# A macaron block on one core: four transpositions moved from TensorE to DMAs between SBUF tiles, side work moved to GpSimd, pieces reordered

**Trace summary.** The page is one execution under the profiler, slowest core; times in us unless marked ns, Lnnn a source line. Parts: engine busy times, 40 slices in busy tenths (PEclk is TensorE's granted clock), DMA queues, the critical chain, the costliest instruction groups (busy, mean ns, idle before and its releaser), DMA issues.

```text
span 3749.0 us, 100987 instructions
## 1 busy us (share of the span) xinstructions
PE 3279.6 (87%) x34852; PEld 2127.6 (57%) x34852; DVE 3160.0 (84%) x7634; ACT 2855.8 (76%) x4147; POOL 1937.8 (52%) x3099
## 2 busy tenths in 40 slices
PE   0578999999999998999999999999989999999875
PEld 0345566666556665666556665666656666566543
DVE  6467988888889888899888888999889999888764
ACT  2356888888888887888888887888878888887652
POOL 2433555555555555555545555555545555555334
PEclk9689999999999999999999999999999999999987
DMA  1011111111011111110111111011111110111100
GB/s 40 6 35 35 37 40 36 35 35 40 28 39 40 40 34 34 37 40 29 38 41 38 34 36 36 29 38 41 40 34 35 37 40 29 37 40 36 36 8 10
DMA packets 128512, 128.68 MB, mean 34 GB/s; under 512 B 26976, under 2 KB 111328, under 8 KB 127968
## 3 DMA queue, kind: packets, MB, share of 16 engines
q1 hardware_dynamic: 127968, 121.79, 10.2%
HBM read 70.32 MB, written 50.33 MB: 32 GB/s over the span
## 4 chain that ended last, share of the span: by engine, by line
PE 66%; DVE 16%; issue 7%; ACT 5%; POOL 2%; SPq 2%; DMA 1%; DVEq 0%; ACTq 0%; POOLq 0%
PE s L593 19%; PE mix L765 13%; PE mix L593 8%; PE pv_bank L693 7%; PE s L624 4%; PE s L607 4%; DVE s_max L1049 4%; ACT probs L839 3%; PE trb L660 3%; DVE h L1059 2%; PE pv_bank L701 1%; DVE h_lift L1077 1%; PE tra L670 1%; PE s L630 1%; DVE h_scale L1110 1%
## 5 line engine op out<-in xcount | busy, mean ns | idle before, releaser
L839 ACT ACTIVATE probs<-s,cst 128x1024 f32<-128x1024 f32 (+1 forms) x768 | 743.2, 968 | 299.8 <-PE s L630 296.2
L1049 DVE TENSOR_REDUCE s_max<-s 128x2 f32<-128x1024 f32 (+3 forms) x1024 | 815.5, 817 | 97.4 <-PE s L613 91.3
L765 PE MATMUL mix<-wd_p,hz 128*128 128x256 f16 (+1 forms) x4608 | 601.5, 282 | 11.7 <-issue 4.9
L593 PE MATMUL s<-wg_p,hz 128*128 128x352 f16 x3072 | 555.4, 318 | 42.3 <-ACT probs L839 37.9
L552 POOL TENSOR_TENSOR h_scaled<-h,h_rec 128x704 f32<-128x704 f32 x256 | 354.6, 1385 | 415.3 <-DVE h_mul_lo L1115 415.3
L593 PE MATMUL s<-wu_p,hz 128*128 128x352 f16 x3072 | 509.9, 316 | 15.8 <-DVE s_max L1049 14.8
L765 PEld LDWEIGHTS mix<-wd_p,hz 128*128 128x128 f16 (+1 forms) x4608 | 423.8, 100 | 139.6 <-issue 64.6
L518 POOL TENSOR_TENSOR z_parts<-z_q,z_mul_hi 128x256 f16<-128x256 f16 x256 | 159.0, 621 | 648.6 <-DVE z_q L1071 648.6
L624 PE MATMUL s<-q_rows,k_rows 50*128 50x512 f16 (+3 forms) x2048 | 322.7, 303 | 117.8 <-ACT probs L839 94.3
L607 PE MATMUL s<-k_rows,q_rows 48*128 48x512 f16 (+3 forms) x2048 | 346.6, 307 | 86.1 <-issue 39.2
L593 PEld LDWEIGHTS s<-wu_p,hz 128*128 128x128 f16 x3072 | 295.1, 99 | 202.1 <-DVE s_max L1049 35.6
(11 more groups left out here) (165 smaller groups left out, 7509.2 us busy)
## 6 DMA issues: line engine op xcount, KB each, us to landing
q_rows<-bounce SPq DMA_DIRECT2D x384, 64.0 KB, 2.3
k_rows<-bounce SPq DMA_DIRECT2D x384, 64.0 KB, 2.3
x_in<-in_L_attn_x_dram SPq DMA_DIRECT2D x128, 128.0 KB, 2.0
bounce<-q_parts SPq DMA_DIRECT2D x64, 256.0 KB, 2.0
bounce<-k_parts SPq DMA_DIRECT2D x64, 256.0 KB, 2.1
out_dram<-y_out SPq DMA_DIRECT2D x128, 128.0 KB, 1.7
q_rows<-m_hi SPq DMA_DIRECT2D x512, 1.0 KB
q_rows<-m_lo SPq DMA_DIRECT2D x512, 1.0 KB
```

The costliest lines, as they stand in the source:

```text
L593: last = pe.matmul(out_ap, lhs(c, a, k), rhs(c, b, k), start=(c == 0 and n == 0), stop=(c == chunks - 1 and n == 2))
L765: last = pe.matmul(mix[:, 0:D], hz[0:f_rows[c], st.s % 2, 2 * c + a, :], wd_p[0:f_rows[c], c, b, :], start=(c == 0 and p == 0), stop=(c == ...
L839: act.activation(probs[:, p % 4, :, first:first + wide], s2[:, :, 0:wide], ACT.Exp, scale=score_mul).then_inc(exp_done, 1)
L1049: last = dve.tensor_reduce(s_max[:, n % 2, :].rearrange("p (a i) -> p a i", i=TILES)[:, :, i], s1[:, :, at:at + (i + 1) * P], X_AXIS, ALU.max)
```

**Starting point.**

| | before |
|---|---|
| time, median of 3 | 3760.8 us |
| the profiled execution: time, span | 3750.76 us, 3749.0 us |
| granted TensorE clock, mean | 0.968 |
| PE busy | 3279.6 us (87%) |
| VectorE (DVE) busy | 3160.0 us (84%) |
| ScalarE (ACT) busy | 2855.8 us (76%) |
| GpSimd (POOL) busy | 1937.8 us (52%) |
| DMA, mean rate | 34 GB/s |
| chain that ended last | PE 66%, DVE 16%, issue 7%, ACT 5%, POOL 2% |

**Task.**

```python
def fp4_quant_dequant(x):           # blocks of 16 along the last dim
    scale = jnp.maximum(jnp.max(jnp.abs(xb), axis=-1, keepdims=True) / 6.0, 1e-12)
    idx = jnp.searchsorted(_MID, jnp.abs(xb / scale))
    return _GRID[idx] * jnp.sign(xb) * scale
def ffn(x):
    h = silu(fp4_linear(x, w_gate)) * fp4_linear(x, w_up)
    return fp4_linear(h, w_down)
def attention(x):                    # 16 heads of 16, causal, softmax
    ...
    return out @ W_o
x = x + 0.5 * ffn(layernorm(x))
x = x + attention(layernorm(x))
x = x + 0.5 * ffn(layernorm(x))
```

**Modification.** The float16 halves of z and h, and now also of za and o, are turned by DMAs from SBUF to SBUF with `transpose=True`, issued by SyncE; the TensorE transposes and the ScalarE copies out of PSUM go. For za and o, ScalarE takes the high half of the not yet turned tile (`a_high`, `o_high`), and GpSimd the low half. The row maxima m are copied out of PSUM once (`m_raw`), and their low half and the small factors of z and h are made on GpSimd in place of VectorE. The spreading of Q and K takes 2 DMAs where it took 6 (with one more DMA into DRAM before), the maxima 2 where there were 4. The down-projection gets a PSUM bank of its own in place of `mix`. The order of pieces and the offsets between the engines' steps are new on every engine.

```diff
-    LAGS = {"A": 0, "Z": 1, "B": 2, "T": 3, "C": 3, "P": 4, "D": 4, "R": 5, "E": 6}
+    LAGS = {"A": 0, "Z": 1, "B": 2, "T": 2, "C": 3, "P": 4, "D": 4, "R": 5, "E": 6, "X": 5}
...
+        down_bank, down_full, down_free = tra, tra_full, tra_free
...
# SyncE
             def send(st, half, a):
...
-                    sp.dma_start(bounce[a, half], (q_parts, k_parts)[a][:, :, :]).then_inc(bounced[a][half], 16)
+                    parts, extra = (q_parts, k_parts)[a], 2 * a
+                    sp.dma_start(bounce[a, half, 1 - a:3 - a].rearrange("r p t -> p r t"), parts[:, :, :]).then_inc(bounced[a][half], 16)
+                    sp.dma_start(bounce[a, half, extra], parts[:, 0, :]).then_inc(bounced[a][half], 16)
             def spread(st, half, a):
...
-                    for r, part in enumerate(((0, 0, 1), (0, 1, 0))[a]):
-                        for c in range(2):
-                            at = 64 * c + DH * r
-                            sp.dma_start((q_rows, k_rows)[a][at:at + DH, 4 * half:4 * half + 4, :],
-                                         bounce[a, half].rearrange("(h c d) l t -> l c d h t", c=2, d=DH)[part, c]).then_inc(stacked[a][half], 16)
+                    for c in range(2):
+                        sp.dma_start((q_rows, k_rows)[a][64 * c:64 * c + K1, 4 * half:4 * half + 4, :],
+                                     bounce[a, half].rearrange("r (c d h) t -> c r d (h t)", c=2, d=DH)[c]).then_inc(stacked[a][half], 16)
             def rows(st):
...
                     for r, m in ((K1, m_hi), (K1 + 1, m_lo)):
-                        for a in range(2):
-                            sp.dma_start(q_rows[64 * a + r:64 * a + r + 1, p, :].rearrange("o (i t) -> o i t", t=P),
-                                         m[TILES * a:TILES * (a + 1), :]).then_inc(m_rows, 16)
+                        sp.dma_start(q_rows[r:64 + r + 1:64, p, :], m[:, :]).then_inc(m_rows, 16)
+            def turn_z(st):
...
+                    sp.wait_ge(z_ready, ((st.n("T") + 1) * 2).value)
+                    sp.sem_inc(passed, 1)
+                    sp.dma_start(zT[:, n % 2, :, :], z_parts[:, n % 2, :, :].rearrange("q p d -> q (p d)"), transpose=True).then_inc(z_turned[n % 2], 16)
+            def turn_h(st):
...
+                    sp.wait_ge(h_ready, ((st.n("X") + 1) * 2).value)
+                    sp.sem_inc(passed, 1)
+                    sp.dma_start(hT[:, n % 2, :, :], h_parts[:, n % 2, :, :].rearrange("q p f -> q (p f)"), transpose=True).then_inc(h_turned[n % 2], 16)
+            def turn_a(st): ...
+                    sp.dma_start(aT[:, :, :, t * P:(t + 1) * P].rearrange("q p c t -> q (p c) t"),
+                                 za_parts[:, n % 2, :, :].rearrange("q p d -> q (p d)"), transpose=True).then_inc(a_turned[t], 16)
+            def turn_p(st): ...
+                    sp.dma_start(oT[:, n % 2, :, :, :].rearrange("q p c t -> q (p c) t"),
+                                 o_parts[:, b % 2, t, :, :].rearrange("q p d -> q (p d)"), transpose=True).then_inc(o_turned[n % 2], 16)
             def step(st):
-                send(st.back(2), 0, 0)
-                rows(st.back(1))
-                spread(st.back(3), 1, 0)
-                spread(st.back(2), 0, 0)
-                send(st.back(1), 0, 1)
-                spread(st.back(1), 0, 1)
-                io(st.back(2))
-                send(st.back(1), 1, 1)
-                send(st.back(1), 1, 0)
-                spread(st.back(1), 1, 1)
+                send(st.back(2), 1, 0)
+                spread(st.back(4), 1, 0)
+                send(st.back(2), 1, 1)
+                send(st.back(2), 0, 1)
+                spread(st.back(2), 0, 0)
+                spread(st.back(3), 1, 1)
+                spread(st.back(2), 0, 1)
+                turn_p(st.back(1))
+                turn_z(st.back(2))
+                turn_a(st.back(2))
+                io(st.back(2))
+                rows(st.back(1))
+                turn_h(st.back(1))
+                send(st.back(1), 0, 0)
# GpSimd
+            def z_factors(st): ...
+                    pool.tensor_tensor(z_mul_hi[:, g, :], z_scale[:, g, :], one.broadcast_to((P, D // BLOCK)), ALU.mult).then_inc(z_muls, 1)
+                    pool.tensor_tensor(z_mul_lo[:, g, :], z_scale[:, g, :], z_mul_hi[:, g, :], ALU.subtract).then_inc(z_muls, 1)
+            def h_factors(st): ...
+                    pool.tensor_tensor(h_mul[:, g, :], h_scale[:, n % 4, 0:NBLK], h_rec[:, g, NBLK:NBLK + 1].broadcast_to((P, NBLK)), ...
+                    pool.tensor_tensor(h_mul_hi[:, g, :], h_mul[:, g, :], one.broadcast_to((P, NBLK)), ALU.mult).then_inc(h_muls, 1)
+                    pool.tensor_tensor(h_mul_lo[:, g, :], h_mul[:, g, :], h_mul_hi[:, g, :], ALU.subtract).then_inc(h_muls, 1)
+            def m_low(st): ...
+                    pool.tensor_tensor(m_lo[:, :], m_raw[:, :], m_hi[:, :], ALU.subtract).then_inc(m_split, 1)
+            def a_low(st): ...
+                    pool.tensor_tensor(za_parts[:, g, 1, :], za[:, g, :], za_parts[:, g, 0, :], ALU.subtract).then_inc(a_split, 1)
+            def o_low(st): ...
+                    pool.tensor_tensor(o_parts[:, b % 2, :, 1, cols], o_tok[:, n % 2, :, :], o_parts[:, b % 2, :, 0, cols], ...
             def step(st):
-                h_rescale(st.back(1))
-                z_rescale(st.back(1))
-                z_root(st.back(1))
-                z_normal(st.back(1))
-                a_root(st.back(1))
-                h_normal(st)
+                h_normal(st.back(3))
+                h_factors(st.back(3))
+                z_root(st.back(4))
+                z_rescale(st.back(3))
+                a_low(st.back(4))
+                o_low(st.back(3))
+                a_root(st.back(3))
+                h_rescale(st.back(2))
+                z_factors(st.back(3))
+                m_low(st.back(2))
+                z_normal(st.back(3))
# TensorE: turn_h, turn_hz and turn_go are removed
             def down(st):
...
-                pe.wait_ge(trb_free, (st.n("trb", "E1") + 1).value)
-                pe.wait_ge(tra_free, (st.n("tra", "ET") + 1).value)
-                pe.wait_ge(mix_free, st.n("mix", "E").value)
+                pe.wait_ge(h_turned[st.number("E") % 2], ((st.n("E").share(2) + 1) * 16).value)
+                pe.wait_ge(down_free, st.n(down_group, "E").value)
...
             def step(st):
...
+                by_query(st.back(2), 0)
+                by_key(st.back(2), 1)
+                down(st.back(2))
+                qk(st.back(2), 0, 1)
+                by_key(st.back(2), 2)
+                by_query(st.back(2), 1)
+                qk(st.back(2), 1, 1)
+                qk(st.back(2), 1, 0)
+                qk(st.back(2), 0, 0)
+                gate(st.back(2), 0)
+                by_query(st.back(2), 2)
+                gate(st.back(2), 1)
+                project(st.back(1))
+                up(st.back(2), 0)
+                by_key(st.back(1), 0)
+                up(st.back(2), 1)
+                turn_o(st.back(1))
+                vee(st.back(1), 0)
+                vee(st.back(1), 1)
+                values(st.back(1))
+                turn_m(st.back(1))
# ScalarE: turned_h, turned_hz and go_high are removed
+                    act.activation(m_raw[:, :], trb[0:2 * TILES, 0:P], ACT.Copy, scale=-1.0 / 256).then_inc(trb_free, 1)
+                    act.wait_ge(trb_free, (st.n("trb", "M") + 1).value)
+                    act.activation(m_hi[:, :], m_raw[:, :], ACT.Copy).then_inc(m_top, 1)
+            def a_high(st): ...
+                    act.activation(za_parts[:, n % 2, 0, :], za[:, n % 2, :], ACT.Copy).then_inc(a_top, 1)
+            def o_high(st): ...
+                    act.activation(o_parts[:, b % 2, :, 0, 4 * DH * k:4 * DH * (k + 1)], o_tok[:, n % 2, :, :], ACT.Copy).then_inc(o_top, 1)
# VectorE: m_low, go_low, z_mul_*, h_mul_* are removed; the order of pieces is new
```

More of the change, by code:

```diff
@@ L73, in __mul__, with share @@
         return Count(self.base * n, self.slope * n, self.turn)
-    def half(self):
-        return Count(self.base // 2, self.slope // 2, self.turn)
+    def share(self, ways):
+        return Count(self.base // ways, self.slope // ways, self.turn)
     @property
@@ L116, in __init__ @@
                 count(name, name, s)
+        self.step_of = {(name, n): s for (group, name, s), n in self.number.items()}
         for s in range(self.first, self.last):
@@ L279, in macaron_kernel @@
         s_max = sb("s_max", [P, 2, 2 * TILES])
+        m_raw = sb("m_raw", [2 * TILES, P])
         m_hi = sb("m_hi", [2 * TILES, P], F16)
@@ L305, in macaron_kernel @@
         gate_undo, h_floor, up_mul, score_mul, o_undo = (cst[:, c:c + 1] for c in range(2, 7))
-        spare = cst[:, 8:9]
+        spare, one = cst[:, 8:9], cst[:, 9:10]
         w_scale = [cst[:, 16 + c:17 + c] for c in range(7)]
@@ new lines, in turn_z @@
+            def turn_z(st):
+                if st.has("T"):
+                    n = st.number("T")
+                    if n >= 2:
```

(135 more changed lines are left out.)

280 lines of the change are left out of this document (131 added, 149 removed).

**Forecast.** TensorE's list was taken to bound the steady part, VectorE and ScalarE following closely; 0.95 us less a step over some 270 steps gave 3760 - 255 = 3505 us. Predicted 3500 us, range 3380 to 4000 us.

**Outcome.** Run time went up by 6.5%.

The changed kernel takes 4003.5 us (median of 4, 3992.3 to 4024.5) against 3762.0 us for the kernel before beside it: a ratio of 1.065 (95% interval 1.060 to 1.069). It is slower by 6.5%. The forecast was 3500 us.

A forecast was written before the change was run, and what follows sets the result against it.

The forecast's parts named there:

- the sum: Whole kernel: 0.95 us saved a step over some 270 steps is 255 us, so 3760 - 255 = 3505 us.
- The warning: SyncE's queue: slow transposing DMAs hold back maxima, Q and K; h's way adds waits; about 4030 us, chance of slower 0.32.
- TensorE's saving: TensorE, each step: transposes leave, 1.1 us of 13.4; work 12.4 to 11.3 us, waits about 1 us, step 12.3 to 12.5.
- the ends of the program change little: Start and end of the program, outside the some 270 steps: little change, no us given.
- GpSimd's load: GpSimd, each step: takes some 1.5 us more and stays below the other engines.
- VectorE's relief: VectorE, each step: loses small operations such as a 0.26 us one, about 1.2 us in all.

**Why the prediction was wrong.**

**Main cause: row transfers that keep three packets in flight.** The change also replaced six DMAs that spread Q or K from DRAM, each over 16 partitions, by two over 48, whose source has three copies as its slowest dimension. That alone decided the outcome. With those two cut into six, each within one copy (wide transfers, in what follows), and nothing else undone, the changed kernel took 3593.7 us instead of 4003.5: 410 us less, and 4.4% faster than the kernel before. Put alone into the kernel before, the change of the row transfers took it from 3759.5 to 4167.4 us; with the same three copies in DRAM but six DMAs of 16 partitions that was 3789.9 us. Cut in two along the heads, so smaller but with the same outer dimension, they left the changed kernel at 3967.6 us. So it is neither the size nor the number. Whether the 3 at the source is enough, or the 48 partitions at the destination are needed too, was not separated.

The trace shows the width: of the 4096-byte packets of these transfers exactly three were under way for 649 of 814 us. While TensorE waited for the rows of K, the 16 DMA engines were mostly one to two tenths busy, as three working engines of 16 would be, and moved mostly 55 to 92 GB/s, with 215 to 276 where a transposing DMA ran between. Two of these DMAs, 384 KB together, took 6.5 us from their first packet to their last, which is 61 GB/s. The Trainium skill states a rule for this in DMA: Bandwidth & Descriptors, section "Why a DMA increments its semaphore by 16 and not by 1": the number of DMA engines is the largest up to 16 that divides the slowest dimension of both access patterns, here 3 and 48, so 3. The trace agrees, with its three packets at a time.

**The failed step: the sum left out the row transfers.** The prediction priced what left TensorE, ScalarE and VectorE, and for SyncE named only that transposing DMAs might hold up the rows of the maxima and of Q and K. It gave nothing for the new shape of the row transfers themselves, which the diff shows: the fall from six DMAs to two got no term. Measured, it is 410 us in the changed kernel and 378 us in the kernel before. The cost falls on two of the eight steps that a batch takes, +7.2 and +3.4 us, where the two halves of a batch's rows are first needed; an average over a stretch hides that. Per batch, TensorE waited about 9 us at the point where it needs these rows (some of it for its branch back to the loop's start) and 3 us for z's transposing DMA. Its own work was 12.1 us a step at a granted clock of 0.92, against 11.6 at 0.97 with wide transfers. Widening them made a batch 12.2 us shorter (117.1 to 104.9).

**The warning had nearly the right size and the wrong cause, which is luck.** Its time for the other side was about 4030 us, by slow transposing DMAs. With those replaced by plain copies of the same bytes (the transposition left out) the changed kernel still took 3930.4 us, 73 us less, and with the row transfers widened the same replacement gave 27 us (3593.7 to 3566.3). A transposing DMA of h holds SyncE for 1.4 us and lands in 3.3 to 3.4 us, and z's in 2.4 us when the row transfers are wide. That z's took 3.6 us in the changed kernel (median from 600 to 3000 us; at worst 9.2) was mostly the narrow transfers in front of it: TensorE's wait for it fell from 60 to 10 us in 2400 us without a touch on it.

**TensorE's saving came, most of what it should bring did not.** The forecast took 1.1 us of work a step from TensorE, left the waits at about 1 us and came to a gain of 0.95 us a step. With the row transfers widened TensorE is busy 11.6 us a step where it was 12.5 (600 to 3000 us; the granted clock is 0.97 there against 0.99 before), so 0.9 us less. But its waits grew from 1.0 to 1.5 us a step, and over 224 steps in the middle a step went from 13.5 to 13.1 us only: 97 us. The forecast also said that the ends of the program change little; filling and draining the pipeline took 63 us less (727 to 664 us). Together this is 160 us between the two profiled executions and 166 between the medians (3759.5 to 3593.7 us), where 255 were forecast. Replacing the transposing DMAs as well leaves it at 3566.3.

**GpSimd's load was mis-sized too.** It was to take 1.5 us more a step and stay below the others. With wide transfers it takes 3.0 more (7.4 to 10.4 us), which is above ScalarE's 9.7.

**VectorE's relief was mis-sized.** It was to lose 1.2 us a step, and lost 0.4: 12.0 us before, 11.6 with wide transfers. The operations that were removed had taken 1.5 us a step (262 us in 178 steps of the kernel before), more than forecast, but those that stayed grew by 1.1 us. Groups from 600 to 3000 us (busy, mean ns, idle before), first of the kernel before, then of the changed kernel with wide transfers:

```profile
L1096 DVE TENSOR_SCALAR z_scale<-z_scale 128x16 f32<-128x16 f32 x178 | 34.7, 195 | 6.2
L1111 DVE TENSOR_SCALAR h_scale<-h_scale,cst 128x44 f32<-128x44 f32 x178 | 44.0, 247 | 6.3
```

```profile
L1184 DVE TENSOR_SCALAR z_scale<-z_scale 128x16 f32<-128x16 f32 x183 | 129.7, 709 | 6.3
L1200 DVE TENSOR_SCALAR h_scale<-h_scale,cst 128x44 f32<-128x44 f32 x183 | 67.6, 369 | 6.5
```

The same operation on 128 x 16 elements takes 709 ns instead of 195. One of them, in the time order of the changed kernel with wide transfers (start us, us), VectorE and then GpSimd:

```profile
2027.72 0.55 DVE L1184 TENSOR_SCALAR z_scale<-z_scale 128x16 f32<-128x16 f32 x1
```

```profile
2026.87 1.38 POOL L597 TENSOR_TENSOR h_parts<-h_q,h_mul_hi 128x704 f16<-128x704 f16 x1 [1.05 <-DVE h_q L1172]
```

It ends at 2028.27 us, as GpSimd's operation does (2028.25). Of the 256 in the whole run, the 205 that overlapped most with one of GpSimd's rescales take 804 ns on average (195 to 1378), the 11 beside nothing 175 ns; before, the 186 with no GpSimd neighbour took 174 ns each. All 199 that take over 300 ns end within 60 ns of the end of a GpSimd operation. The growth of the two groups shown alone gives 0.6 us a step back. That the VectorE operations wait for GpSimd's fits all this, but it is not shown by a run: a kernel with another order of these pieces was not tried. The Trainium skill, GPSIMD Engine Reference, section "Key points", says that GpSimd shares its SBUF interfaces with VectorE and that the two contend in some of VectorE's forms; the trace agrees for this operation, with 804 ns beside a rescale against 175 ns beside nothing, but does not show which form it has. In that kernel TensorE's longest wait is for VectorE: the first score matmul of a pair waits 127 us in 2400 for the reductions to row maxima, 7 before. How much of that is the stretching and how much the new order was not separated.

**What stays open.** The steps in the middle gained 0.4 us each where 0.95 was forecast. How much of the difference is VectorE's stretching, how much the additional DMA into DRAM with the new layout (30 us in the kernel before), how much the transposing DMAs (27 us) and how much the new order of pieces was not taken apart. Nor was it shown why the ends became shorter.

**What to carry to other kernels.**

Merging DMAs can narrow them: look at the slowest dimension of both sides, since two merged DMAs whose outer dimension is 3 ran at 61 GB/s and cost 410 us of 4004, while six DMAs of 16 partitions, though they hold SyncE longer, landed in 2.2 us each. When a few steps of a period carry all the loss, compare the period step by step and ask what only those steps need. Check in the trace that the operations that stay keep their length when work moves to another engine: here a relief of 1.5 us a step on VectorE left 0.4.

**What the runs showed of the hardware.**

- A DMA between DRAM and SBUF whose source has an outer dimension of 3 kept three packets in flight and about 61 to 65 GB/s (two of 192 KB in 6.5 us, four in 12.2 us). Others issued behind it land late too: `out_dram<-y_out` in 7.7 us instead of 1.7.
- An SBUF to SBUF transposing DMA of 128 x 512 float16 held SyncE for 1.2 us and landed in 2.4 us; one of 128 x 1536 held it 1.4 us and landed in 3.3 us. As plain copies of the same bytes they held it 0.5 us and landed in 2.0 and 2.6 us. The changed kernel has 659,456 packets of 256 bytes where there were 4,096. In the kernels with wide row transfers the DMA busy share was 40% with the transposing DMAs and 29% with plain copies.
- A VectorE operation of 174 ns took up to 1378 ns, the length of a GpSimd operation, when it met one.
- TensorE's branch to the start of its loop took 5.8 to 8.3 us each in the changed kernel and 5.3 to 6.8 with its narrow transfers cut in two, and 3.4 to 4.2 us in the kernels that lack the narrow row transfers, the transposing DMAs or both. Why was not tested.
